# Cross-attention steps of a decoder layer: where in the step TensorE multiplies one tile's probabilities with the values, and where VectorE normalises two of the results

### What does this kernel compute?

```python
x = x + _L0_attn_ref(_layernorm(x), ...)                    # first block: attention over 4 rows, per token
# second block, 4 rows x 2048 tokens, 512 features, 16 heads of 32, 128 context positions
qm = _split_heads(q @ Wq.T + bq)                            # q = _layernorm(x)
km = _split_heads(k @ Wk.T + bk)                            # k = v = context
vm = _split_heads(v @ Wv.T + bv)
scores = jnp.einsum('bnlh,bnph->bnlp', qm, km) / np.sqrt(HEAD_DIM)
attn = jax.nn.softmax(jnp.where(mask, scores, MASK_FILL), axis=-1)
out = jnp.einsum('bnlp,bnph->bnlh', attn, vm)
x = x + out.transpose(0, 2, 1, 3).reshape(B, L, D_MODEL) @ Wo.T + bo
# feed-forward part, 64 columns, each a sum of 16 hinges
s = _layernorm(x) @ Win + bin_
g = jnp.einsum('btmh,mh->btm', relu(s[..., None] * W1 + b1), W2) + b2
x = x + g @ Wout + bout
```

### What was edited?

On TensorE, `values(3)` moves from behind `ffn_in(j - 1)` to ahead of it. On VectorE, `normalise(3)`, which waits for `values(3)`, moves from behind the first run of hinges (three of them, where there are any) to ahead of it; `normalise(0)` moves from behind `tops(0, 3)` to between `tops(0, 1)` and `tops(0, 2)`. No operation is added, removed or changed in size. The order of the turns of the ring stays the same.

```diff
@@ TensorE, step
                 norm_T(2)
                 norm_T(3)
+                values(3)
                 if is_step(j, TILES - 1):
-                    values(3)
                     ending()
                     return
                 ffn_in(j - 1)
-                values(3)
                 norm2_T(3)
                 for m in range(DK):
                     queries(m)
@@ VectorE, step
                 tops(0, 0)
                 attn_lo(0)
                 tops(0, 1)
+                normalise(0)
                 tops(0, 2)
                 tops(0, 3)
-                normalise(0)
                 add_attn(0)
...
                 norm_lo(2)
                 norm_lo(3)
+                normalise(3)
                 if is_step(j, TILES - 1):
-                    normalise(3)
                     ending()
                     return
...
                 for m in range(DK):
                     hinges(*HINGE_RUNS[m])
                     if m == 0:
-                        normalise(3)
                         norm2_lo(3)
```

### Where does the old version spend its time?

How to read it: one execution, slowest core, us unless ns; L and a number is a source line. 1 busy time by engine, 2 the same in 40 slices (tenths; PEclk the granted TensorE clock), 3 DMA queues, 4 the chain that set the end, 5 groups by cost and what they waited for, 6 DMA issues and landing times.

```text
span 1732.2 us, 35727 instructions
## 1 busy us (share of the span) xinstructions
PE 1623.2 (94%) x13312; PEld 1334.3 (77%) x13312; DVE 1423.1 (82%) x1963; ACT 976.1 (56%) x2332; POOL 1139.6 (66%) x785
## 2 busy tenths in 40 slices
PE   6899999999999999998689999999999999999995
PEld 5678888888888888887577877778777777777774
DVE  6789888888889888877668888888888888888876
ACT  3434444433344444434267777778777777677763
POOL 3276666666677776669377866677666677666750
PEclk9999999999999999999699999999999999999997
DMA  5311111111101111153144433553335444345431
GB/s 214 125 35 44 49 49 49 49 49 49 45 27 49 37 36 49 50 109 58 50 94 95 88 76 88 113 119 83 93 76 112 113 94 95 72 103 113 88 69 55
DMA packets 207950, 132.52 MB, mean 77 GB/s; under 512 B 157376, under 2 KB 165696, under 8 KB 207808
## 3 DMA queue, kind: packets, MB, share of 16 engines
q1 hardware_dynamic: 207232, 130.53, 30.0%
q10 hardware_dynamic: 576, 0.07, 0.0%
HBM read 59.92 MB, written 37.09 MB: 56 GB/s over the span
## 4 chain that ended last, share of the span: by engine, by line
PE 34%; DVE 8%; ACT 6%; issue 2%; POOL 1%; DMA 0%; DVEq 0%; ACTq 0%; POOLq 0%
PE ring L1538 19%; PE sc L1566 5%; PE ring L1543 4%; PE ring L1578 3%; ACT prob_c L1758 2%; PE sc L1538 2%; PE sc L1558 2%; DVE g_sb L1885 2%; DVE ntop L1912 1%; DVE x L1952 1%; ACT sc L1735 1%; ACT p L1776 1%; DVE wqkv L1867 1%; DVE g_sb L1882 1%; DVE attn_c L1978 1%
## 5 line engine op out<-in xcount | busy, mean ns | idle before, releaser
L452 PE MATMUL qb<-wqkv,xT 128*128 128x512 f32 x2304 | 551.7, 393 | 6.1 <-DVE wqkv L1022 6.1
L452 PEld LDWEIGHTS qb<-wqkv,xT 128*128 128x128 f32 x2304 | 429.5, 189 | 93.6 <-DVE wqkv L1022 6.3
L1758 ACT ACTIVATE prob_c<-sc,ntop 128x128 f32<-128x128 f32 x1024 | 287.7, 389 | 40.7 <-DVE ntop L1912 38.1
L1538 PE MATMUL ring<-wqkv 128*128 128x512 f32 x960 | 250.1, 407 | 28.1 <-DVE wqkv L1894 19.0
L1538 PEld LDWEIGHTS ring<-wqkv 128*128 128x128 f32 x960 | 173.3, 190 | 82.2 <-DVE wqkv L1894 25.5
L357 POOL TENSOR_TENSOR prod_pool<-v,prob 128x1024 f32<-128x1024 f32 x64 | 181.8, 2841 | 65.6 <-DVE prob L917 60.4
L1912 DVE TENSOR_REDUCE ntop<-sc 128x4 f32<-128x512 f32 x256 | 171.8, 683 | 34.7 <-PE sc L1566 34.7
L588 PE MATMUL ob<-wout,aT 128*128 128x512 f32 x768 | 192.0, 399 | 0.8 <-DVE aT L947 0.8
L668 ACT ACTIVATE v<-qb 128x512 f32<-128x512 f32 x64 | 38.3, 598 | 259.7 <-PE qb L452 249.4
L1538 PE MATMUL ring<-xT_c,wqkv 128*128 128x512 f32 x720 | 175.8, 400 | 2.6 <-DVE attn_c L1978 2.6
L668 ACT ACTIVATE qk<-qb 128x512 f32<-128x512 f32 x128 | 76.1, 595 | 175.8 <-PE qb L452 175.8
(11 more groups left out here) (153 smaller groups left out, 3302.3 us busy)
## 6 DMA issues: line engine op xcount, KB each, us to landing
x_tile<-in_x SPq DMA_DIRECT2D x16, 1024.0 KB, 5.5
x_scratch<-xres SPq DMA_DIRECT2D x16, 1024.0 KB, 4.6
x_tile<-x_scratch SPq DMA_DIRECT2D x16, 1024.0 KB, 5.5
out<-x SPq DMA_DIRECT2D x64, 256.0 KB, 2.1
kt<-k_scratch SPq DMA_DIRECT2D x16, 512.0 KB, 3.7
v_c<-v_scratch SPq DMA_DIRECT2D x16, 272.0 KB, 4.4
raw<-in_wqkv SPq DMA_DIRECT2D x3, 1024.0 KB, 8.9
pT<-p SPq DMA_TRANSPOSE x128, 3.3
```

Source lines behind the costliest of these rows:

```text
L452: last = nc.tensor.matmul(qb[g % 4][:, :], xT[p][a][:, k, t * P:(t + 1) * P], wqkv[b][:, k, c * D:(c + 1) * D], start=(n == 0), stop=(n == ...
L1538: last = nc.tensor.matmul(dst, s, m, start=(n == 0), stop=(n == len(terms) - 1))
L1758: last = nc.scalar.activation(prob[:, h, :], sc[g][:, (h % 4) * C:(h % 4 + 1) * C], ACT.Exp, bias=ntop[:, h:h + 1])
```

### What were the times without the change?

| what | value |
|---|---|
| time, median of 3 | 1735.77 us |
| the profiled execution: its time, its span | 1734.14 us, 1732.2 us |
| PE busy | 1623.2 us (94%) |
| DVE busy | 1423.1 us (82%) |
| ACT busy | 976.1 us (56%) |
| POOL busy | 1139.6 us (66%) |
| last gate values of three neighbouring steps (L1894) | first start 1110.2 us, last start 1217.1 us |
| TensorE's granted clock, whole span | 0.984 |

### What was expected?

TensorE was taken to bound the second block, so a new wait is what counts. 1735.8 us plus 7 (step end) and 4.5 (head) gave 1747 us, lowered to 1745 us, between 1736 and 1753, with chance 0.70 for slower.

### Faster or slower?

Change in run time: +0.52%.

The changed kernel takes 1744.49 us (median of 5 runs, 1742.64 to 1746.28) against 1734.99 us before (median of 5): it is slower by about half a percent, the ratio 1.0052 with a 95% interval of 1.0038 to 1.0067, which is 6.6 to 11.6 us.

The account below looks back on a forecast made before the run.

Parts of the forecast that it names:

- The idle time before values(3): End of a step, TensorE: values(3) waits until out_proj(3)'s addition frees its second bank; about 0.7 us idle.
- The wait that goes: End of a step: the second query product no longer waits on the normalisation behind three hinges; 0.21 us saved.
- The net of the end of the step: Idle time against the saved wait, with later hinges and gate shifting along: about +0.5 us a step, +7 us in 14 steps.
- The head of the step: normalise(0) delays the maxima and exponentials of groups 2 and 3; next scores 0.3 us later, +4 to +5 us in 16 steps.
- The other side: Later hinges free ScalarE and VectorE, so no 0.7 us idle; only the 0.21 us wait goes: 1733 us; faster: chance 0.13.
- The sum: Whole kernel: 1735.8 + 7 + 4.5 = 1747 us, with 1745 us likeliest because TensorE's later waits may absorb some head shift.

### Why was the prediction right on the time and wrong on one of its two costs?

**The main cause.** The change made the kernel slower because it took away the work that TensorE had at hand while a PSUM bank was still being emptied. `values(3)` needs the bank that VectorE frees with the addition of the output projection. Before, a product of twelve matmuls that needs no such bank ran in that time. After the change, TensorE idled for 0.81 us before `values(3)` in each repeating step. The runs show this from both sides. With the two moves at the end of the step alone, the kernel took 1743.15 us; with six of the twelve matmuls put back ahead of `values(3)` and nothing else changed, the idle time was gone and it took 1730.05 us, where the kernel before took 1737.1 us on the same chip. And with the addition made to end later in the changed kernel, `values(3)` started 2.6 us later, and the kernel took 1807.5 us against 1739.3 us for the kernel before (one run of each, on another chip).

**The idle time before values(3)**, forecast as 0.7 us from the end of the transposes (1200.80) and the end of the addition (1201.52), held: the profile shows 0.80 to 0.81 us, of which 0.10 us is the handover from the end of the addition (1209.33) to `values(3)` (1209.43). From the start of the transposes to the start of the query products, the step grew by 0.99 us. The rest of the growth is that the product before started at 1200.56, 0.24 us ahead of the modelled end of the transposes, and that overlap is lost as well.

**The wait that goes**, of the second query product on the normalisation, was forecast at 0.21 us, the idle time that the row shows. It went, but it was worth 0.47 us: the four products took 11.95 us with it and 11.48 us without. The rest probably lies in the weight loads; no run sets it apart. The row of the weight load ahead of that product showed 0.64 us of idle time: it too had waited for the bank, and did not run under the product before it. The Trainium skill, "TensorE: Matmul & The Clock Gate", section "Step-by-step: what each phase is for", says that TensorE pulls weight loads ahead of matmuls that are still running, so that the next weights load while the present matmul works. By that rule a stop that holds both costs the exposed load as well, and the trace agrees, with 0.64 us on the loads beside 0.21 us on the matmuls and 0.47 us in all.

**The net of the end of the step**, forecast as +0.5 us a step and +7 us in 14 steps, held, with some luck: both terms were too small by about the same 0.3 us, and the net is 0.99 - 0.47 = +0.52 us a step. With the moves at the end of the step alone, the kernel took 1743.15 us against 1737.1 us (3.5 to 8.0 us more), and its repeating steps took 5.9 us more in the two profiles.

**The head of the step** is the step of the prediction that failed. It said that normalise(0) between the maxima makes the exponentials end later than TensorE can wait, and costs 0.3 us in each of 16 steps, 4 to 5 us. With that move alone the kernel took 1737.59 us against 1737.1 us, -1.2 to +1.9 us. The mechanism was there, but its size was not. The slack was read rightly: the exponentials ended 0.49 us before TensorE's next scores. The start of groups 2 and 3 was right too, forecast at 1225.0, which is 7.18 us into a step that began at 1217.82, and measured at 7.10 us. What was wrong is how long they then take. From 1225.0 to the forecast end of 1227.35 it is 2.35 us, but the kernel before ran twelve exponentials in 3.20 us, so these eight take 2.13 us by that row, and they took 2.18 us. They ended 0.48 us later than before and not 0.73 us later, and so just within the slack. With 2.13 us in the same sum the end is 1227.13, and next to nothing is left of the 0.3 us.

**The other side**, that the start of the hinges and the additions would rearrange so that the idle time doesn't appear (1733 us), did not come. But its VectorE half was the better kernel: with normalise(3) moved ahead of the hinges and nothing else, the kernel took 1729.16 us, 4.5 to 9.2 us less than before, since the stop of the query products goes and `values(3)` keeps the product ahead of it. The later start of the hinges cost nothing: the wait for the gate at the end of the step stayed at 0.80 us, as in the kernel before. The last hinges stand behind the third query product, not behind the first.

**The sum**, 1747 us, was lowered to 1745 us on the guess that part of the shift at the head would be absorbed where TensorE waits again further on. That isn't what happened: there was next to no shift to absorb, 0.05 us a step. The measured time is 1744.49 us, 9.5 us over the kernel before, of which the repeating steps show 8.0 us in the profiles. The term of 7 us for the end of the step was sound, but that the forecast time lay within 1 us of the measured one is luck: the head's term stood for a cost that the head doesn't have, and some 1.5 us of the 9.5 us have no cause shown. That the full change (ratio 1.0038 to 1.0067) costs more than its end alone (1.0020 to 1.0046) isn't shown; the intervals overlap.

### What carries over to other kernels?

Before moving a product ahead of another on TensorE, ask who empties the bank it writes, and when: in this kernel an accumulation into a bank outside the ring was the filler for that time, and half of it was enough. The Trainium skill, "Perfetto Trace Analysis", section "Matmuls", advises to rotate independent groups of matmuls through different banks so that emptying one overlaps the next; the ring here does so, and the trace shows the limit, 0.81 us of idle time, where the next turn comes around before its bank is empty. A change of two halves should be tried as two: here the VectorE half alone was a gain of 4.5 to 9.2 us, the TensorE half undid it and more, and the third move, at the head of the step, cost nothing that can be measured.

### What did the runs show of the hardware that was not expected?

The name behind an idle time can be that of the wrong one of two waits. `values(3)` waits for the taking of two banks, and the profile names `xT_c` as releaser of 0.81 us, although that instruction ended at 1208.73 and `values(3)` started at 1209.43. The addition ended at 1209.33. With the addition moved later, the start followed it, under the same name. In both traces a copy `xT_c` ends 0.70 us before the start, so the traces alone don't tell the two apart; the kernel does. The copy that ends there in the second trace is of another bank, and that of the bank that `values(3)` takes had ended 3.3 us before. The other handovers from VectorE to TensorE at the end of a step are short as well: from the end of the normalisation to the second query product it was 0.05 us in the kernel before (1208.27 to 1208.32).

A longer wait cost more than its length, and what was added goes with the clock. With the addition moved behind another norm tile, TensorE idled for 3.41 us and then had a low granted clock for the next work. The windows of that kernel (start:end us, their length, TensorE's busy time and count, granted clock, share of the DMA engines, GB/s):

```profile
1168.00:1173.50 5.50, 2.12 (x14) 1.00 1.06 266
1173.50:1176.00 2.50, 2.47 (x51) 0.61 0.23 45
1176.00:1178.00 2.00, 2.00 (x8) 0.63 1.65 157
1178.00:1192.00 14.00, 12.95 (x58) 1.00 0.39 104
```

At 0.61 and 0.63, the engine was for most of these 4.5 us at the lower of its two levels, 1.2 GHz of 2.4 GHz. The twelve matmuls there took 4.25 us in place of 3.05 us. That is 1.2 us on top of the 2.6 us of the wait, and the next step shows the same (3.38 us of idle time, then 4.22 us). In 14 steps the two make some 53 us, an estimate, of the 59 us; the rest is open. The idle time of 0.81 us in the changed kernel did not do this: its twelve matmuls took 3.05 us, and the granted clock of its repeating steps is 1.00.
